# Moving the output projection from the fourth to the ninth step of its attention group

**Profile.** One profiled execution on the slowest core, in us unless ns is written; L12 is line 12 of the kernel. 1 busy time (PEld: TensorE's weight loads), 2 busy tenths in 40 slices (PEclk: granted clock), 3 DMA queues, 4 the chain that ended last, 5 costly groups with the idle time before them and its releaser, 6 DMA issues. The chain is left out here.

```text
span 1897.4 us, 41267 instructions
## 1 busy us (share of the span) xinstructions
PE 1687.8 (89%) x15356; PEld 739.4 (39%) x15356; DVE 1474.5 (78%) x2202; ACT 1393.0 (73%) x2697; POOL 663.2 (35%) x1052
## 2 busy tenths in 40 slices
PE   3899989999998998997486899899999989998994
PEld 2322222222222226897373222222222222237894
DVE  4999979989998963543555999899989989935544
ACT  4499979988997995443335699899989988984441
POOL 4700033244143224574024500232433243243663
PEclk9899999999999999999697999999999999999997
DMA  3323414121111105675103210111110121025775
GB/s 118 115 102 117 169 49 177 44 58 31 26 50 34 26 20 156 192 257 166 70 1 100 86 27 25 33 42 29 49 36 24 31 60 36 8 69 171 217 244 202
DMA packets 105718, 164.50 MB, mean 87 GB/s; under 512 B 38144, under 2 KB 65280, under 8 KB 105520
## 3 DMA queue, kind: packets, MB, share of 16 engines
q1 hardware_dynamic: 96432, 143.14, 24.5%
q0 software_dynamic: 9088, 18.76, 2.8%
HBM read 98.35 MB, written 57.42 MB: 82 GB/s over the span
## 5 line engine op out<-in xcount | busy, mean ns | idle before, releaser
L1090 DVE TENSOR_REDUCE nmax<-ps 128x2 f32<-128x1024 f32 x1024 | 1176.1, 1212 | 104.5 <-PE ps L1664 103.0
L911 ACT ACTIVATE pbuf<-ps 128x512 f32<-128x512 f32 x2048 | 1106.3, 597 | 86.9 <-PE ps L1650 65.6
L1679 PE MATMUL ps<-pbuf,vst 128*32 128x256 f32 x8192 | 658.4, 393 | 23.6 <-ACT ct L888 23.2
L1664 PE MATMUL ps<-ks,qs 48*128 48x512 bf16 x2048 | 399.8, 388 | 32.1 <-DVE nmax L1090 23.8
L1650 PE MATMUL ps<-qs,ks 51*128 51x512 bf16 x2048 | 409.9, 388 | 0.2
L1679 PEld LDWEIGHTS ps<-pbuf,vst 128*32 128x32 f32 x8192 | 164.7, 108 | 388.9 <-issue 215.4
L1650 PEld LDWEIGHTS ps<-qs,ks 51*128 51x128 bf16 x2048 | 103.9, 93 | 426.7 <-ACT pbuf L911 373.0
L960 ACT ACTIVATE mh<-ps,wt 128x256 f32<-128x256 f32 x312 | 126.1, 470 | 145.0 <-PE ps L1787 145.0
L598 POOL CAST nm<-negm 128x16 bf16<-128x16 f32 x64 | 13.0, 203 | 597.6 <-DVE negm L1098 597.6
L737 POOL DMA_INDIRECT y_scratch<-ysb,goes x156 | 151.2, 969 | 84.3 <-DVE ysb L1445 48.0
L1787 PE MATMUL ps<-mx,wt 128*128 128x256 f32 x624 | 151.5, 386 | 3.1 <-DVE mx L1427 3.1
(11 more groups left out here) (240 smaller groups left out, 1154.6 us busy)
## 6 DMA issues: line engine op xcount, KB each, us to landing
wt<-in_w SPq DMA_DIRECT2D x78, 578.0 KB
rows_scratch<-wt SPq DMA_DIRECT2D x52, 417.5 KB, 4.6
part_scratch<-qkv SPq DMA_DIRECT2D x32, 384.0 KB, 2.6
ks<-part_scratch SPq DMA_DIRECT2D x384, 32.0 KB
qs<-part_scratch SPq DMA_DIRECT2D x384, 32.0 KB
xt<-rows_scratch SPq DMA_DIRECT2D x78, 130.0 KB
qkv<-y_scratch SPq DMA_DIRECT2D x16, 512.0 KB, 7.0
qkv<-ct SPq DMA_DIRECT2D x240, 16.0 KB
```

The lines of the kernel that those rows point to most:

```text
L911: act.activation(pbuf[:, step % 3, u, :], ps[:, s_bank(i), :], ACT.Exp, scale=SCALE).then_inc(s_taken, 1)
L1090: dve.tensor_reduce(nmax[:, half, kh, 4 * j + 2 * u:4 * j + 2 * u + 2], ps[:, bank:bank + 2, :], AX.X, ALU.max, negate=True).then_inc(max_ ...
L1664: last = mm(ps[:, bank + hb, :], qs[G % 3][rows, pair, first:first + P], ks[G % 3][rows, pair, kh * 512:kh * 512 + 512], start=True, stop= ...
L1679: last = mm(ps[32 * u:32 * u + 32, PV_BANK, cut], vst[G % 2][:, s % 8, u, :], pbuf[:, (G * 16 + s) % 3, u, cut], start=(s % 8 == 0 and par ...
```

**Timings so far.**

| what | value |
|---|---|
| median of 3 runs | 1896.62 us |
| profiled execution | 1899.19 us, span 1897.4 us |
| TensorE matmul busy | 1687.8 us (89%) |
| VectorE busy | 1474.5 us (78%) |
| ScalarE busy | 1393.0 us (73%) |
| GpSimd busy | 663.2 us (35%) |
| mean granted TensorE clock | 0.955 of full speed |
| exponentials (L911) | 1106.3 us, 2048 of them |
| row maxima (L1090) | 1176.1 us, 1024 of them |

**Computes.**

```python
def ffn(x, ln1_g, ln1_b, ln2_g, ln2_b, Wq, Wk, Wv, Wo, Wg, W1, b1, W2, b2):
    h = layernorm(x, ln1_g, ln1_b)
    q, k, v = (split_heads(h @ W, heads=16, dim=8) for W in (Wq, Wk, Wv))
    attn = softmax(q @ k.T / sqrt(8))                # 1024 x 1024 per head and batch
    x = x + (attn @ v) @ Wo                          # "wo": the output projection
    m = layernorm(x, ln2_g, ln2_b)                   # "zt" turns its rows for the gate
    probs = softmax(m @ Wg)                          # "lg": the logits of 8 experts
    wts, idx = top_k(probs, 2)                       # "pre", "cnt": places in the experts' lists
    return x + sum(wts[k] * expert[idx[k]](m) for k in range(2))

x = x + 0.5 * ffn(layernorm(x), ...)
x = x + retention(layernorm(x), ...)
x = x + 0.5 * ffn(layernorm(x), ...)
```

**Change tried.** The output projection goes from the fourth step (index 3) to the ninth (index 8) of groups 4, 5, 8, 9, 12 and 13 of both layers. The transposition of the normed rows goes from step 13 to 15 (counted from 0 from here on), the gate's product from step 15 to step 1 of the next group, and the prefix product ("pre") from 13 to 15. VectorE's and ScalarE's parts of the same work go along: the statistics from step 6 and 7 to 10 and 11, the gate's reductions and its exponential by one or two steps. On GpSimd the residual is cut in two: its normed input is still made early, while the sum with the projection comes after the maxima of the next group's first half have been split. No instruction with data is added or taken away.

```diff
@@ asides
     if b is not None and gi < 2:
-        put(3, "wo", 2 * b + gi)
+        put(8, "wo", 2 * b + gi)
     if b is not None and gi < 2:
-        put(13, "zt", 2 * b + gi)
-        put(15, "lg", 2 * b + gi)
+        put(15, "zt", 2 * b + gi)
+    if b is not None and gi in (1, 2):
+        put(1, "lg", 2 * b + gi - 1)
     if b is not None and gi == 2:
-        put(13, "pre", b)
+        put(15, "pre", b)
@@ GpSimd, residual
                     last = pool.tensor_scalar(x2[:, j * D:(j + 1) * D], x[:, t * D:(t + 1) * D], mean[:, t:t + 1],
                                               rstd[:, t:t + 1], ALU.subtract, ALU.mult)
-                chain.link(last)
+                last.then_inc(z_ready, 1)
+
+            def residual_sum(layer, c):
+
+                pool.wait_ge(z_ready, layer * (CHUNKS - 2) + c + 1)
                 pool.wait_ge(s_taken, S_SLOT[layer, "wo", c] + 1)
                 pool.tensor_tensor(x2, x2, wo_out, ALU.add).then_inc(x2_ready, 1)
@@ GpSimd, attend (after split_max of the next group's first half)
                     if b is not None and gi < 2:
+                        residual_sum(layer, 2 * b + gi)
                         norm2(layer, 2 * b + gi)
@@ ScalarE, attend
-                        if s == 2 and g % 4 == 2 and mixed_batch(g) is not None:
+                        if s == 4 and g % 4 == 2 and mixed_batch(g) is not None:
                             expo(layer, mixed_batch(g))
@@ VectorE, mix_early
-                if gi < 2 and s == 6:
+                if gi < 2 and s == 10:
                     ln2_stats(layer, 2 * b + gi)
-                if gi < 2 and s == 7:
+                if gi < 2 and s == 11:
                     ln2_mean(layer, 2 * b + gi)
@@
-            REDUCE_AT = {0: 0, 3: 1, 4: 2, 5: 3, 7: 4, 10: 5, 12: 6}
+            REDUCE_AT = {2: 0, 5: 1, 6: 2, 7: 3, 9: 4, 11: 5, 13: 6}
```

More of the change, by code:

```diff
@@ L349, in macaron @@
         nm_turned = [sem(f"nm_turned{i}") for i in range(2)]
+        z_ready = sem("z_ready")
         x2_ready, x_halved, ln_ready, zn2_ready = (sem("x2_ready"), sem("x_halved"), sem("ln_ready"),
```

**After the run.** The kernel now needs 1.6% less time.

The changed kernel takes 1867.04 us (median of 4 runs, 1864.71 to 1871.37) against 1897.56 us before in the same measurement: ratio 0.9842, 95% interval 0.9820 to 0.9863, so 30.5 us or 1.6% faster. Its profiled execution has a span of 1865.7 us and a mean granted clock of 0.967 (before 1897.4 us and 0.955).

A forecast was written before the change was run, and what follows sets the result against it. TensorE was taken to set the pace of the attention stages, stopping six times at the projection: 26.9 + 6 x 1.5 = 36 us, less 6 us not coming back, so 1896.6 - 30 = 1867 us, between 1860 and 1879.

The forecast's parts named there:

- main step: Projection in groups 4, 8, 12, both layers: five steps later is 12 us later, so all six TensorE waits, 26.9 us, should vanish.
- the cost of the stops: TensorE's six stops at the projection: wait plus about 1.5 us each, 26.9 + 6 x 1.5 = 36 us.
- what would not come back: 6 us taken off the 36 for reciprocals, late maxima in layer 0's group 4 and fuller second halves, leaving 30 us.
- the reciprocals: VectorE's reciprocal of the shares stays in the six first halves, some 0.5 us each.
- the fuller halves: Second halves get projection, statistics and transposition in one; part of the 6 us taken off, without its own size.
- The late maxima: Layer 0's group 4: second half's maxima sent from 249.63 us, 1.5 us plus landing; TensorE would want them at about 252.
- The way to the slower side: Projection-to-transposition chain: 15 us estimated of 17.5; at 21, twelve stops cost 42 us, about 1908 us; slower with 0.04.

**Why the prediction was right, and where a term of it was not.**

The prediction was 1867 us; 1867.04 us was measured, 30.5 us less than before. Its main step was right. Of its two terms the cost of the stops was put 3 us too low (36 for 38.7) and what would not come back 2 us too low (6 for 8.2), so that the number fits this closely is luck.

The attention works through groups of 16 steps. A first half below is the first eight steps of a group, and a stretch is the five half groups from the start of group 4, 8 or 12 of either layer, six stretches in all.

**The main cause: TensorE's stops at the projection are gone.** The argument was that TensorE stopped six times, 26.9 us in all, at the fourth step of groups 4, 8 and 12 for GpSimd's product with the shares, that all engines stood still with it, and that five steps later the product is there. The runs show it from three sides. With the projection alone put back to the fourth step, all later small products staying at their new places, the kernel took 1900.71 us and the waits were 27.1 us. With the projection alone moved, to the sixth step, and nothing else but its statistics, it took 1864.97 us. With the product freed from the shares' transfers (the division left out) and nothing moved, it took 1866.84 us. The rearrangement of the transposition, the gate's product and the reductions has no part in the gain: moved along with the projection they leave an undisturbed stretch at 100.74 us and the half group behind it at 19.35 us, against 100.84 and 18.95 us with the projection alone at the sixth step, so they cost 0.3 us each time. The transposition had to move with a projection at the ninth step, since the chain between the two takes 17.0 us and five steps are only some 12.

**What a stop costs beyond itself.** Wait plus 1.5 us was put for each, 36 us in all; against first halves without the wait (20.38 us) it was 38.7 us. What goes beyond the waits is mostly the clock: in layer 0's group 12 the granted clock was 1.00 up to the stop of 4.26 us and 0.50 for the 5.3 us behind it, and eight products that took 0.64 us before the stop took 1.08 us after it. By my estimate 5.3 us at the 1.2 GHz level lose some 2.6 us against 2.4 GHz; the half lost 2.3 us beyond its wait (26.90 - 20.38 - 4.26). The Trainium skill, "TensorE: Matmul & The Clock Gate", "Part 1: The HAM clock gate", describes these two levels and puts them down to how busy TensorE has been; the trace agrees, with 1.00 before the stop and 0.50 behind it.

**The term that was mis-sized.** 6 us were taken off the 36: about 3 us for reciprocals of the shares that stay in the first halves, and the rest, not divided further, because in layer 0's group 4 the row maxima would arrive a little late and because the second halves get fuller. Measured, the reciprocals and the fuller halves took nothing away: five stretches became 31.8 us shorter and the half groups behind them 2.0 us longer, 29.8 us won, where their stops had cost 29.2 us. The late maxima were far larger than a part of 3 us: the stretch from layer 0's group 4 went from 110.78 to 111.04 us, so that the 9.5 us which its first half had lost to the stop (29.89 against 20.38) came back nowhere. The step was right in kind, since TensorE did stop at the ninth step for the transfer of the maxima, for 2.87 us; but it counted only that first stop and not its price. Another of 3.0 us follows in group 5, and with both the granted clock averages 0.95 over the 111.04 us, against 1.00 in the other stretches. What holds these transfers up are the transfers that clear the routing rows in layer 0, which SyncE issues ahead of them: with the clearing ahead of the two stopped transfers (issued from 230.06 and 283.73 us on) put later, the same stretch took 100.74 us, exactly as long as in layer 1. The time stayed at 1867.63 us, since the clearing then held up GpSimd for 8.4 us in group 7. So one of six waits was only traded for others, and five gave the gain.

The Trainium skill, "DMA: Bandwidth & Descriptors", "Queues, rings and completion order", says that on each DMA engine descriptors are consumed in ring order. The trace agrees: the little transfer of the shares that SyncE issued behind eight clearing transfers held up its successor, which waits for it to land, for 5.3 us (236.92 to 242.22), and with the clearing moved away for 1.5 us (235.01 to 236.47).

**The way to the slower side.** It was said that the chain from the projection to the transposition of the normed rows would take 15 us of the 17.5 us there are, and that with 21 us twelve stops would cost 42 us and the time would be 1908 us. In group 8 of layer 0 it took 17.0 us (421.12 to 438.08); the transposition began at 439.34 us and waited for nothing. GpSimd's part of it (start, duration), where the 4.14 us are its wait for VectorE's statistics, which stand at fixed steps:

```profile
428.04 1.27 POOL L637 TENSOR_TENSOR x<-x,wo_out 128x512 f32<-128x512 f32 x1
433.46 0.23 POOL L643 TENSOR_SCALAR var<-mv 128x4 f32<-128x4 f32 x1 [4.14 <-DVE mv L1227]
433.77 1.05 POOL L644 TENSOR_TENSOR rs<-var,inverse_root 128x4 f32<-128x4 f32 x1
434.93 3.15 POOL L648 TENSOR_SCALAR zn<-x,mv,rs 128x128 f32<-128x128 f32 x4
```

The chain was 2 us longer than estimated, the seven steps took 18.2 us instead of 17.5, and only 1.3 us were left. The place is right by little.

**What to carry to other kernels.**

A wait in the list of the pacing engine is worth moving when the engines beside it stop too, and the clock behind it is part of its price: 26.9 us of waits cost 38.7 us here. Delay the consumer just past its input: the projection two steps later gave 1865 us, five steps later with everything behind it rearranged 1867 us. Ask at once what the next wait in line is, above all for transfers that one sequencer issues in order: where bulk transfers stood ahead of small ones, the largest wait of all was not removed but handed on.

**What was not expected of the hardware.**

The gate's product writes 8 columns at a time, the projection 128, yet a half group that received it in this change (group 6's first half, which also has its reductions shifted by one or two steps) went from 20.00 to 20.92 us, about as much as a first half loses with the projection (19.20 against 20.03 with it at the sixth step). The product alone was not tried, so it stays open how much of the 0.92 us is its own.
